# Accumulating expert outputs straight into a longer output tensor, without an intermediate sum tensor

**Profiler page.** How to read it: one execution, slowest core, us unless ns; L and a number is a source line. 1 busy time by engine, 2 the same in 40 slices (tenths; PEclk the granted TensorE clock), 3 DMA queues, 4 the chain that set the end, 5 groups by cost and what they waited for, 6 DMA issues and landing times.

```text
span 616.3 us, 31884 instructions
## 1 busy us (share of the span) xinstructions
PE 528.4 (86%) x13027; PEld 484.7 (79%) x13028; DVE 405.3 (66%) x971; ACT 316.5 (51%) x838; POOL 126.5 (21%) x97
## 2 busy tenths in 40 slices
PE   4999999999696698997986692599999999999992
PEld 4888888888586587987976692489999999999991
DVE  3666666666497846847747527568777877777770
ACT  4555555555563544545544412256666666666550
POOL 0000000000053430431420000203332332233222
PEclk9999999999797887997999765599999999999997
DMA  5700000000500000000007017005555931222113
GB/s 157 312 0 0 0 0 0 0 0 0 180 0 3 1 1 4 1 1 2 0 1 247 1 63 262 26 10 172 166 150 171 342 73 26 34 34 26 26 26 85
DMA packets 21483, 40.06 MB, mean 65 GB/s; under 512 B 1984, under 2 KB 15680, under 8 KB 21184
## 3 DMA queue, kind: packets, MB, share of 16 engines
q1 hardware_dynamic: 16992, 33.53, 15.5%
q0 software_dynamic: 4464, 6.16, 6.0%
HBM read 34.44 MB, written 6.29 MB: 66 GB/s over the span
## 4 chain that ended last, share of the span: by engine, by line
PE 73%; DVE 10%; issue 9%; ACT 4%; POOL 2%; DVEq 1%; POOLq 0%; ACTq 0%
PE bank L1231 23%; PE bank L1143 14%; PE bank L1428 11%; PE bank L1308 8%; PE bank L1165 6%; PE bank L1417 3%; DVE split_inputs L916 2%; DVE work L882 1%; POOL work L500 1%; DVE work L877 1%; PE bank L1293 1%; ACT split_inputs L646 1%; PE bank L1343 1%; PE bank L1304 1%; PE bank L1389 1%
## 5 line engine op out<-in xcount | busy, mean ns | idle before, releaser
L1231 PE MATMUL bank<-split_weights,split_inputs 128*128 128x448 f32 (+1 forms) x600 | 139.4, 382 | 2.5 <-DVE split_inputs L1097 2.1
L1231 PEld LDWEIGHTS bank<-split_weights,split_inputs 128*128 128x128 f32 x600 | 112.3, 191 | 13.9 <-ACT work L626 1.8
L966 DVE TENSOR_TENSOR split_weights<-work,split_weights 128x896 fp32r<-128x896 f32 x96 | 102.5, 1090 | 30.1 <-ACT split_weights L704 30.0
L1143 PE MATMUL bank<-work 128*32 128x64 f32 x5384 | 111.4, 224 | 10.2 <-ACT work L562 7.6
L500 POOL TENSOR_TENSOR work<-work 128x512 f32<-128x512 f32 x40 | 53.2, 1334 | 253.3 <-DVE work L882 253.3
L704 ACT ACTIVATE split_weights<-work 128x896 fp32r (+1 forms) x96 | 87.9, 945 | 31.4 <-issue 30.4
L1143 PEld LDWEIGHTS bank<-work 128*32 128x32 f32 x5384 | 86.8, 110 | 15.7 <-issue 7.8
L1428 PE MATMUL bank<-work 128*128 x322 | 73.4, 379 | 0.5 <-ACT work L739 0.5
L1231 PE MATMUL bank<-split_inputs,split_weights 128*128 128x256 f32 x480 | 69.3, 310 | 4.7 <-DVE split_inputs L872 3.8
L1231 PEld LDWEIGHTS bank<-split_inputs,split_weights 128*128 128x128 f32 x480 | 67.0, 218 | 6.0 <-issue 4.7
L574 ACT ACTIVATE work<-bank 128x64 f32<-128x64 f32 x256 | 43.3, 221 | 53.5 <-PE bank L1143 53.5
(11 more groups left out here) (143 smaller groups left out, 583.0 us busy)
## 6 DMA issues: line engine op xcount, KB each, us to landing
work<-w SPq DMA_DIRECT2D x24, 896.0 KB, 6.7
work<-wqkv SPq DMA_DIRECT2D x1, 2688.0 KB, 10.8
work<-wo SPq DMA_DIRECT2D x1, 1792.0 KB, 14.7
normed_rows<-trace SPq DMA_DIRECT2D x1, 1024.0 KB, 10.6
drive<-drive_in SPq DMA_DIRECT2D x1, 864.0 KB, 6.0
work<-x_tok SPq DMA_DIRECT2D x1, 768.0 KB, 4.7
sum<-drive SPq DMA_DIRECT2D x1, 768.0 KB, 3.8
work<-wqkv SPq DMA_DIRECT2D x1, 384.0 KB, 4.2
```

What stands on the lines that cost most here:

```text
L966: tt(up_piece(par, q, 1), raw_piece(turn, q), as_f32(up_piece(par, q, 0)), ALU.subtract).then_inc(up_low, 1)
L1143: last = mm(bank[to][own, 0:W], scale_of[scale][:, own], x, start=start, stop=stop, skip_group_check=True)
L1231: last = mm(out, stat_of(a), move_of(b), start=(at == 0), stop=(at == n - 1))
```

**Starting point.**

| | before |
|---|---|
| time, median of 3 (lowest to highest) | 617.97 us (617.11 to 619.77) |
| the profiled execution's own time | 618.44 us |
| its span | 616.3 us |
| TensorE matmul busy | 528.4 us (86%) |
| TensorE weight load busy | 484.7 us (79%) |
| VectorE busy | 405.3 us (66%) |
| ScalarE busy | 316.5 us (51%) |
| GpSimd busy | 126.5 us (21%) |
| HBM read / written | 34.44 MB / 6.29 MB |

**Computes.**

```python
ht = rmsnorm(attended, ff_ln_w).reshape(-1, 256)      # 1024 tokens
top_vals, top_idx = top_k(ht @ gate_w, 2)
gates = softmax(top_vals, axis=-1)
out = zeros_like(ht)
for e in range(8):
    we = sum(gates * (top_idx == e), axis=-1)
    ye = silu(ht @ w1[e]) * (ht @ w3[e]) @ w2[e]
    out = out + we[:, None] * ye
return x_seq + (out.reshape(x_seq.shape) + attended)
```

**Modification.** The tensor `sum` goes. `out` has 1,024 + 128 rows instead of 1,024, the three stores of the residuals and the 23 indirect additions address `out`, and the host takes its first 1,024 rows. The final copy from `sum` to `out` and the wait for it go; SyncE waits for the three stores and for the 23 additions, and ends. The order of the additions and their waits stay.

```diff
-        sum_dram = nc.dram_tensor("sum", (TOK + P, D), F32, kind="Internal").ap()
...
-        sum_ready, out_done = sem("sum_ready"), sem("out_done")
+        sum_ready = sem("sum_ready")
...
-            sum_by_group = sum_dram[0:TOK, :].rearrange("(g p) n -> p g n", p=P)
+            sum_by_group = out[0:TOK, :].rearrange("(g p) n -> p g n", p=P)
...
-            sp.dma_start(sum_dram[TOK:TOK + P, :], x2[:, 0, :]).then_inc(sum_ready, 16)
+            sp.dma_start(out[TOK:TOK + P, :], x2[:, 0, :]).then_inc(sum_ready, 16)
...
+            sp.wait_ge(sum_ready, 48)
             sp.wait_ge(y_out, 16 * SLOT_TILES)
-            sp.dma_start(out, sum_dram[0:TOK, :]).then_inc(out_done, 16)
-            sp.wait_ge(out_done, 16)
...
                 nc.gpsimd.indirect_dma_start(
-                    out=sum_dram, out_offset=bass.IndirectOffsetOnAxis(ap=target_i[:, s:s + 1], axis=0),
+                    out=out, out_offset=bass.IndirectOffsetOnAxis(ap=target_i[:, s:s + 1], axis=0),
                     in_=y_sb[:, s % 2, :], in_offset=None, bounds_check=TOK + P - 1, compute_op=ALU.add).then_inc(y_out, 16)
...
-    out = nc.dram_tensor("out", (TOK, D), F32, kind="ExternalOutput").ap()
+    out = nc.dram_tensor("out", (TOK + P, D), F32, kind="ExternalOutput").ap()
...
-    return np.asarray(r.results[0]["out"]).reshape(B, T, D)
+    return np.asarray(r.results[0]["out"])[0:TOK].reshape(B, T, D)
```

**Outcome.** Run time went down by 0.6%.

| | before | after |
|---|---|---|
| time, median of 11 (lowest to highest) | 617.97 us (616.42 to 620.69, and one of 1,694.89) | 614.23 us (612.84 to 617.68) |
| the profiled execution's own time | 618.44 us | 616.6 us |
| its span | 616.3 us | 614.5 us |
| HBM read / written | 34.44 / 6.29 MB | 33.39 / 5.24 MB |

The ratio of after to before is 0.994, with an interval of 0.9921 to 0.9959: the kernel is faster by 2.5 to 4.9 us. The forecast was 5.9 us, and 614.23 us lies above its range. The run of before at 1,694.89 us stands far above the other ten and counts as a slow run, and the ratio goes by fast runs alone.

A forecast was written before the change was run, and what follows sets the result against it. The prediction took the tail as a chain: last addition, its landing, SyncE's copy, its landing. Removing the last two links gave 617.97 - 5.9 = 612.1 us, with a range of 610.8 to 613.6 us.

The forecast's parts named there:

- The copy is the last work and goes from the path: End of program: removing SyncE's copy of the sum and its landing takes off 6.1 us, or 5.8 us by its parts.
- A few tenths stay for the end of the program: After the last addition's landing: only a few tenths of a us remain for SyncE to pass its wait and the program to end.
- The body doesn't move: Span before the tail: stores and additions keep bytes and order, only the target DRAM tensor differs, so no time change.
- Each addition is held back by the scaled result, not by the landing before it: Steady loop: additions issue 8.84 us apart, held by VectorE's scaled result; landings take 4.4 us, 7.7 at most, leaving slack.
- slow landings in the output tensor: Additions into the output landing in 9.5 us cost 15 us plus 5, about 632 us; slower by over 0.5% given 0.03.

**Why the prediction was wrong.**

It foresaw the direction and the place, and mis-sized the gain: 5.9 us were forecast, 3.7 measured (617.97 to 614.23 us). The kernel is faster because the copy at the end is gone, and by less than the copy's length because GpSimd's drain, its closing instruction, which the copy had hidden, now ends last.

- **"The copy is the last work and goes from the path": right as far as it went.** SyncE issued it at 610.17 and waited 5.2 us for it, in a span of 616.3 us. Without it SyncE is through 612.6 us into a span of 614.5 us.
- **"A few tenths stay for the end of the program": this step failed.** It followed SyncE alone and gave the end of the other engines no term. All engines meet at the end (line 158 in the profile), and GpSimd, which had issued the last addition, needed a drain of 5.96 us (5.94 after) that began 0.2 us ahead of that addition's record: 1.8 us until the record ended and some 4 us more. Before, it ended at 612.1 us, 4 us ahead of the copy's end, so it cost nothing. With the copy gone it ends last, 1.7 us after SyncE is ready, and that is the main cause of the smaller gain: the copy could give back only what it stuck out beyond the drain, 616.3 - 612.1 = 4.2 us, less the 0.2 us from the drain's end to the program's end, so 4.0 us. From the last addition's record to the end, the traces have 9.9 us before and 5.9 after. The sum would have been 617.97 - 4.0 = 614.0 us; 614.23 was measured.
- **How that is shown.** With a further copy of one row put on SyncE's chain after the last landing, which kept SyncE 2.0 us longer, the kernel took 615.54 us against 615.25 without it on the same chip: SyncE had that much room. With GpSimd held until the last addition had landed, so that its drain began 3.9 us after the start of that addition's record instead of 0.2 us before it, and took 3.9 us instead of 5.9, the drain ended 7.8 us after that start instead of 5.7 and the kernel took 617.21 us, 2.0 us more. By the first, SyncE's chain wasn't what ended last; by the second, GpSimd's was.
- **The row was there.** The chain that ended last, in the profile of before (start, length, what), has GpSimd's end of the program, line 158, as its last piece:

```profile
605.70 0.48 issue
606.17 1.77 POOLq L158
```

  This chain leaves out the copy, and follows the drain for 1.77 us only, to the end of the addition's record; the 5.96 us of the drain itself stand in the records of that line. The prediction counted GpSimd's last addition to its landing and left GpSimd's own end out of the sum without a reason.
- **"The body doesn't move": right.** Additions landed after 4.3 us (median), 4.4 before, and from the first to the last of them it was 190.5 us, 190.3 before. With additions and stores turned back to a tensor inside the program and still no copy, the kernel took 614.72 us, against 615.25 into the output; the missing 2 us stayed missing, with the same drain last and the same 190.5 us from the first addition to the last. The profiled body after was 2.2 us later than before, but 1.8 us of that were there when the first store to the tensor was issued (358.0 against 356.2 us), and a second profile of the same kernel had that store at 354.8.
- **"Each addition is held back by the scaled result, not by the landing before it": right for all 23 before and for 22 of 23 after.** In the profile after, the last one waited for the landing of the 22nd by some 0.2 us (that landing at 607.73 us, the scaled rows at 607.05 + 0.48 = 607.53). Slots follow each other in 8.8 us, but the last comes 4.7 us after its forerunner (4.5 before), as no work for a next slot stands between them.
- **The rival "slow landings in the output tensor" didn't come, and its price was too low.** For landings of 9.5 us it took 9.5 us from one addition to the next. The last two additions of after show another 608.60 - 607.73 = 0.9 us from a landing to the start of the next record, so with 22 steps of some 10.4 us, an estimate from these rows, it would have been about 34 us and not 15.

The Trainium skill, page "Perfetto Trace Analysis", section "DMA Instruction — SWDGE (GPSIMD)", says that the profile ends such a record when the last descriptors have been generated, and not when the data have been moved. The trace agrees that the record's end isn't the landing: the last record ends at 608.60 + 1.55 = 610.15 us, and SyncE's wait for its landing ends at 612.4. What the engine does at the record's end no run here shows. The record of the last addition, its landing and the drain behind it thus have three ends, at 610.15, 612.4 and 614.3 us.

**What to carry to other kernels.**

When the last link of a program is taken away, the gain is not that link's length but its distance to the engine that ends second; so write down for every engine when its drain ends, above all for GpSimd if it issues transfers near the end. Here that list (TensorE 605, VectorE 606, GpSimd 612, SyncE 616 us) gives 4.0 us in place of 5.9. And until that drain is out of the way, a short link on another engine costs almost nothing: a copy of one row, which kept SyncE 2.0 us longer after the last landing, cost 0.3 us.

**What was not expected of the hardware.**

- GpSimd's drain after its last indirect addition took 5.85 to 6.01 us in five traces; in the trace of before, SyncE's took 7 ns, VectorE's 0.52, ScalarE's 0.63, and TensorE's 2.5 us, which began while its last products ran.
- Some 4 us of it don't wait for the data: started only after the landing, the drain still took 3.91 us. What GpSimd does in that time isn't shown; whether it would be as long where no transfer of its own came shortly before wasn't tried.
- Before the change acts at all, profiles of these kernels differ by 3.6 us: the first store of the residuals is issued between 354.8 and 358.4 us. Two single spans compare badly at half a per cent; the length from a common event to the end compares well.
